# A two-block transformer with routed experts on one core: zeros of the later lists behind the late weights, last row of the first expert weights on TensorE, first loads planned, routing in fewer calls

## The chip, the core and the metric

One core of a Trainium2 chip runs the whole network in one launch. Its engines work side by side and each has a queue of its own: TensorE (PE, matrix products), VectorE (DVE), ScalarE (ACT), GpSimd (POOL), and SyncE (SP), whose queue here issues nearly all DMA transfers. The metric is the device time of one execution in microseconds.

## The reference

The input is x of 8 batches x 512 tokens x 128 features, float32. Six residual steps follow, each on a layer norm of x:

```python
x = x + 0.5 * experts(layernorm(x))        # mixture 1
x = x + attention(layernorm(x))            # 16 heads, rotary, causal
x = x + 0.5 * experts(layernorm(x))        # mixture 2, the same weights
x = x + 0.5 * quantised_linear(layernorm(x))
x = x + gated_scan_block(layernorm(x))
x = x + 0.5 * quantised_linear(layernorm(x))
```

The experts: a router picks for each token the two best of 8 experts; each is a 128 -> 512 -> 128 network with a ReLU, and the two results are summed with softmax weights:

```python
logits = x @ router_w + router_b
topk_scores, topk_idx = top_k(logits, 2)
gates = softmax(topk_scores)
for each expert e:  h = relu(x @ W1[e] + b1[e]);  acc += (h @ W2[e] + b2[e]) * gate_of(e)
```

## The kernel before

**Routed experts.** Each mixture works through the 8 batches in three phases (`ORDER`: mixture 1 on batches 0 and 1, then 2 to 4, then 5 to 7; then mixture 2 the same), so there are phases 0 to 5. A *unit* is one batch in one mixture (16 in all), a *tile* 128 tokens of it. For each unit, `prep` takes statistics (DVE), a root on GpSimd (line 1621), normalises into a ring of five buffers `zb` (ACT, line 1441), transposes (PE, line 777), makes logits (PE, line 765) and picks two experts (DVE). When all units of a phase are prepared, `route` counts on PE how many tokens each expert has, and DVE turns the counts into a place in a sorted list for each token (`pos`, line 1201) and an expert for each block of 128 places (`ei`, line 1205). `scat` writes each tile's rows into the list in DRAM (`z_scratch`), two indirect DMAs for a tile, issued by GpSimd (line 1651). As an expert's places are rounded up to blocks of 128, the list has places that no token fills, and all of it is set to zero ahead of the scatters. There are two lists, for even and odd phases: phase 0 uses 23 blocks (2,944 rows), later phases 31 (3,968 rows). For each block, SP loads 128 rows (`zin`, pairs of blocks, line 688) and the expert's first weights (`wload`, from a DRAM copy `w_scratch`, a ring of five, line 711); PE and ACT do `hid` and `res`, and the results go to `y_scratch`. `comb` gathers them back (GpSimd, line 1664) and DVE adds them to x (lines 1215 and 1218).

**Last row.** Layer norm makes the 128 features sum to zero, so the first weights are kept with their last row (feature 127) subtracted from the other rows, and the last row's place in the matrix is used for the bias. `w1` arrives with b1 in row 127, and a second array `wr` holds the last row of W1 repeated over 127 partitions (256 KB an expert). `split` subtracts the two on GpSimd (line 1630) and SP writes the result to `w_scratch` (line 678).

**The start.** `begin` issues ten loads in a fixed order ahead of everything: x of batch 0, `small`, `ident`, two router arrays, x of batch 1, `tri`, `mask`, `wt`, `bias`. Then come the sixteen loads of `sload`, the zeros for phase 0 (`FIRST_FILL`, three transfers), copies of the weights, x of the other batches, and in `late` nine arrays that are needed later. The zeros for the other list and for the rest of the first (`LATER_FILL`, five transfers, 4,992 rows) are issued in `zin` behind its sixth transfer:

```python
if n == 5:
    fill(LATER_FILL, l_zero)
```

`filled(w, f)` makes a phase above 0 wait for all five.

**What sets the order.** Each engine's queue is in order. `timetable()` lays all five queues out when the kernel is built: each stage has steps in `STAGES`, each with an engine, a cost and a delay until its result is there, `follows` gives dependencies between stages, and a forward pass takes at each point the step that can start first, ties going to the one with the longest way to the end. Eight passes are made and the best is kept. What stands in `begin` and in the two fills has no step of its own. `ROWS_APART` (2.2 us) is the least distance between two row moves of GpSimd (`scat` beyond phase 0, and `comb`); where other work on GpSimd does not fill the distance, `pause` adds a small operation (line 1642).

Of the kernel before, what the change touches and what calls it, by code (L numbers as in the profile page):

```python
# [15 lines left out]
NB = 8  # L16
S = 512
D = 128
NE = 8
# [50 lines left out]
LATER_FILL = pieces_of(0, PHASE[0].blocks * SB, SLOTS) + pieces_of(1, 0, SLOTS)  # L70
# [17 lines left out]
def lane_before(b):  # L88
# [83 lines left out]
ROWS_APART, ROWS_CALL = 2.2, 1.15  # L172
# [11 lines left out]
def follows(stage, u, k):  # L184

    if stage in ("first", "sload"):
        return []
    if stage == "xload":
        return [("sload", NE - 1, 0)]
    if stage == "late":  # L190
        return [("xload", NB - 3, 0), ("split", NE - 1, 1)]
    if stage == "split":
        return [("sload", u, 0)] if k == 0 else []
    if stage == "prep":
        if k == 0:
            return [("prep", u - 2, 9), ("heads", USES[u][1], 3) if USES[u][0] == 2 else ("xload", USES[u][1] - 2, 0)]
        if k == 3:
            return [("scat", last_tile(OF_UNIT[u - ZR]), 1)] if u >= ZR else []
        if k == 6:
            return [("first", 0, 0)]  # L200
        return [("route", OF_UNIT[u] - 1, 1)] if k == 9 else []
    if stage == "route":
        if k == 0:
            return [("prep", PHASE[u].unit + j, 9) for j in range(PHASE[u].units)] + [("first", 0, 1)]
        return [("comb", last_tile(u - 2), 2)] if u >= 2 else []
    if stage == "scat":
        return [("route", OF_TILE[u], 1)] if k == 0 else []
    if stage == "wload":
        return [("route", OF_BLOCK[u], 1), ("hid", u - WR, 0), ("split", NE - 1, 1)]
# [4 lines left out]
    if stage == "bias":  # L214
        return [("first", 0, 1)] if k == 0 else []
# [38 lines left out]
def network():  # L254


    counts = {"first": 1, "xload": NB - 2, "late": 1, "sload": NE, "split": NE, "wquant": 1, "prep": 2 * NB, "route": PHASES, "scat": NTILE,
# [61 lines left out]
def forward(plan, queues, before, left):  # L319
# [4 lines left out]
    while heads:  # L324
        best = None
        for key, at in heads.items():
# [10 lines left out]
            if moves_rows(stage, u, k):  # L337
# [9 lines left out]
        if moves_rows(stage, u, k):  # L347
            free["R"] = start + ROWS_APART
# [14 lines left out]
def backward(plan, queues, before, rows):  # L363
# [7 lines left out]
    while heads:  # L371
        best = None
        for key, at in heads.items():
# [6 lines left out]
            if moves_rows(*x):  # L380
# [5 lines left out]
        if moves_rows(*x):  # L386
            free["R"] = end + ROWS_APART
# [58 lines left out]
def build(nc, a, out):  # L446
    ctx = ExitStack()
    with ctx:
# [50 lines left out]
        small = sb("small", [128, SMALL + 22])  # L499
        spare = small[:, SMALL + 18:SMALL + 22]  # L500
# [4 lines left out]
        bias_in = lanes[0][0:3, 4:4 + NE + 1, :].rearrange("p e d -> p (e d)")  # L505
        hb3, mhalf, one8 = small[:, SMALL:SMALL + 3], small[:, SMALL + 4:SMALL + 8], small[:, SMALL + 8:SMALL + 16]
        rwt, rwr, rw0 = sb("rwt", [D, NE]), sb("rwr", [D, NE]), sb("rw0", [D, NE])
        o1, o2, cb = sb("o1", [128, TILES, 8]), sb("o2", [128, TILES, 8]), sb("cb", [128, TILES, 8], BF16)
        gate = sb("gate", [128, NB, 2, 4])
        rt = sb("rt", [128, 5, 8 * TILES])  # L510
# [18 lines left out]
        s_w, l_w2, l_bias = sem("s_w"), sem("l_w2"), sem("l_bias")  # L529
# [13 lines left out]
        p_split, p_pause = flow("p_split", "w"), flow("p_pause", "p")  # L543
# [5 lines left out]
        d_route = flow("d_route", "t i c n e s b b2 p m1 p1 m2 p2 pos k k2 ei")  # L549
# [75 lines left out]
        def last_row(n):  # L625

            return (flat(tb[1][2]), flat(tb[1][3]), flat(tb[1][4]), flat(tb[0][4]), ob[:, :], flat(hd), ab[0][:, :], ab[1][:, :])[n]

# [4 lines left out]
        def sync_program(e):  # L633
            w = Waits(e)

            def begin():
                e.dma_start(xs[:, 0, :, :], a["x"][0]).then_inc(l_x[0], 16)
                e.dma_start(small[:, 0:SMALL], a["small"]).then_inc(l_first, 16)
# [3 lines left out]
                e.dma_start(xs[:, 1, :, :], a["x"][1]).then_inc(l_x[1], 16)  # L642
# [14 lines left out]
            def late(_):  # L657
# [8 lines left out]
                e.dma_start(wout[:, :, :], a["wout"]).then_inc(l_late, 16)  # L666
                yield

            def sload(n):
                e.dma_start(P[:, n, :], a["w1"][n]).then_inc(l_raw[n], 16)  # L670
                e.dma_start(last_row(n), a["wr"][n]).then_inc(l_raw[n], 16)
                if n == NE - 1:
                    fill(FIRST_FILL, l_zero0)
                yield

            def split(n):
                w.wait_ge(*p_split.at(n, "w"))
                e.dma_start(wd[128 * n:128 * n + 128, :], P[:, n, :]).then_inc(s_w, 16)
                yield

            def zin(n):
# [8 lines left out]
                if n == 5:  # L690
                    fill(LATER_FILL, l_zero)
# [10 lines left out]
            def wload(u):  # L702
# [3 lines left out]
                if u == 0:  # L706
                    w.wait_ge(s_w, 16 * NE)
# [46 lines left out]
            begin()  # L754
            follow("S", {"sload": sload, "split": split, "xload": xload, "late": late, "wload": wload, "zin": zin, "res": res, "proj": proj, "stack": stack,
# [4 lines left out]
        def tensor_program(e):  # L760
# [19 lines left out]
            def prep(q):  # L780
# [12 lines left out]
                t.then_inc(*t_prep.step(q, "logits"))  # L793
                yield
# [254 lines left out]
            follow("P", {"prep": prep, "route": route, "zin": zin, "hid": hid, "res": res, "proj": proj,  # L1049
# [3 lines left out]
        def vector_program(e):  # L1053
# [112 lines left out]
            def route(f):  # L1166
# [3 lines left out]
                tot, inc, base, ps, m_ = (rt[:, i, :] for i in range(5))  # L1170
# [662 lines left out]
```

## Time and profile before

| | |
|---|---|
| runs | 977.0, 979.24, 981.04 us; median 979.24 |
| profiled execution | 978.61 us |
| its span, first to last instruction | 976.8 us |
| PE busy | 837.3 us (86%) |
| GpSimd busy | 666.3 us (68%) |
| DVE busy | 623.6 us (64%) |
| ACT busy | 550.1 us (56%) |
| DMA moved | 129.65 MB, mean 133 GB/s |
| mean granted TensorE clock | 0.949 |

The span starts with the first instruction, and all times in rows are counted from there. Busy shares are averages over stages that have different limits: the first 160 us hold most of the loads and the first two phases of experts, the middle mixes experts and attention, the last 160 us hold the tail of the quantised layers and the gated block.

### The profile page before, as it was taken

To read this page: it belongs to the slowest core of one execution; us is meant where nothing else is said; L and a number is where in the kernel's file an instruction comes from. 1 tells how busy PE (TensorE), PEld (TensorE's weight loads), DVE (VectorE), ACT (ScalarE), POOL (GpSimd) and SP (SyncE) were. 2 spreads that over 40 slices of the span, in tenths; PEclk is the share of its full clock that TensorE was granted. 3 is DMA by queue.
4 is the path that set the end of the run, shared out by engine and by line. 5 is a ranking of instruction groups with operands and counts; after the bars stand their busy time and mean duration, and the time that the engine had idled before them with its cause. 6 is when DMAs were issued, how large, how long until landed. Compare 5 with 4: busy or idle time off the path is not lost.

```text
span 976.8 us, 23169 instructions
## 1 busy us (share of the span) xinstructions
PE 837.3 (86%) x7489; PEld 615.0 (63%) x7489; DVE 623.6 (64%) x1918; ACT 550.1 (56%) x1221; POOL 666.3 (68%) x851
## 2 busy tenths in 40 slices
PE   2279568987999999999999999999997998757884
PEld 2279568963856576564557555668975997434553
DVE  7650016267589687789978977884435346597674
ACT  2234234436576767666766767677663556744751
POOL 6728996788894337888741897884599983786342
PEclk9999869998999999999999999999998999776897
DMA  8958446583844343453444353433532771110000
GB/s 316 331 209 237 126 130 182 172 225 105 232 141 120 98 136 111 139 157 97 136 116 134 89 152 111 127 92 99 170 111 90 218 219 41 35 28 33 1 11 32
DMA packets 117271, 129.65 MB, mean 133 GB/s; under 512 B 14883, under 2 KB 84643, under 8 KB 117030
## 3 DMA queue, kind: packets, MB, share of 16 engines
q1 hardware_dynamic: 108966, 111.39, 38.8%
q0 software_dynamic: 8192, 16.79, 5.9%
q8 instruction: 66, 1.08, 0.5%
q14 instruction: 47, 0.39, 0.1%
HBM read 87.37 MB, written 40.37 MB: 131 GB/s over the span
## 4 chain that ended last, share of the span: by engine, by line
PE 36%; POOL 34%; DVE 12%; issue 8%; ACT 6%; DMA 3%; SPq 1%; POOLq 0%; DVEq 0%; ACTq 0%
PE bank L765 32%; POOL small L1642 10%; POOL z_scratch L1651 8%; POOL yg L1664 7%; PE bank L777 4%; POOL P L1686 4%; DVE sm_m L1277 2%; DMA yg<-y_scratch,pos 2%; POOL sm_f L1621 1%; ACT P L1441 1%; ACT P L1523 1%; DVE xs L1215 1%; POOL ab L1674 1%; DMA z_scratch<-P 1%; DVE xs L1218 1%
## 5 line engine op out<-in xcount | busy, mean ns | idle before, releaser
L1277 DVE TENSOR_REDUCE sm_m<-bank 128x4 f32<-128x512 f32 (+2 forms) x320 | 204.8, 682 | 52.3 <-PE bank L765 49.6
L1523 ACT ACTIVATE P<-bank 128x512 f32<-128x512 f32 x320 | 173.8, 596 | 32.9 <-PE bank L765 27.3
L765 PE MATMUL bank<-w2r,hb 128*128 x1360 | 188.5, 283 | 0.0
L765 PE MATMUL bank<-zt,wt 128*128 128x128 f32 x1360 | 181.5, 284 | 4.3 <-ACT zt L1466 3.4
L1686 POOL TENSOR_SCALAR_AFFINE_SELECT P<-P 128x256 f32<-128x256 f32 (+1 forms) x320 | 116.1, 383 | 96.4 <-ACT P L1523 92.6
L765 PEld LDWEIGHTS bank<-zt,wt 128*128 128x128 f32 x1360 | 166.6, 197 | 13.4 <-issue 4.8
L1651 POOL DMA_INDIRECT z_scratch<-zb,pos x128 | 131.6, 1028 | 59.5 <-issue 24.6
L765 PEld LDWEIGHTS bank<-w2r,hb 128*128 128x128 f32 x1360 | 166.2, 193 | 2.6 <-issue 0.7
L1482 ACT ACTIVATE hb<-bank 128x512 f32<-128x512 f32 x170 | 100.9, 596 | 96.2 <-PE bank L765 83.3
L1642 POOL TENSOR_TENSOR small<-small 128x4 f32<-128x4 f32 x137 | 145.4, 1061 | 10.6 <-DVE pos L1201 7.2
L1664 POOL DMA_INDIRECT yg<-y_scratch,pos x128 | 130.6, 1020 | 23.7 <-issue 20.7
L765 PE MATMUL bank<-P,Va 128*16 128x512 f32 (+3 forms) x1024 | 91.7, 440 | 0.8 <-POOL P L1686 0.8
L1215 DVE SCALAR_TENSOR_TENSOR xs<-yg,gate,xs 128x128 f32<-128x128 f32 x64 | 33.1, 517 | 50.7 <-DMA yg<-y_scratch,pos 43.5
L765 PE MATMUL bank<-Ks,Qs 48*128 48x128 bf16 (+3 forms) x512 | 61.3, 303 | 2.9 <-DVE sm_m L1277 1.6
L765 PE MATMUL bank<-Qs,Ks 51*128 51x128 bf16 (+3 forms) x512 | 58.4, 304 | 5.4 <-ACT P L1523 2.0
L1466 ACT ACTIVATE zt<-bank 128x256 f32<-128x256 f32 x88 | 32.5, 372 | 34.7 <-PE bank L777 25.4
L1474 ACT ACTIVATE yt<-bank 128x256 f32<-128x256 f32 x88 | 32.8, 374 | 28.6 <-PE bank L765 24.7
L765 PE MATMUL bank<-mk 64*128 64x128 bf16 (+1 forms) x1024 | 48.6, 203 | 0.0
L765 PEld LDWEIGHTS bank<-mk 64*128 64x128 bf16 x1024 | 40.2, 95 | 12.9 <-issue 0.4
L777 PE MATMUL bank<-ident,zb 128*128 128x128 f32 x64 | 13.4, 346 | 39.6 <-ACT zb L1441 35.7
L1139 DVE MAX8 sm_p<-bank 128x8 f32<-128x8 f32 x64 | 6.1, 157 | 62.9 <-issue 33.4
L765 PE MATMUL bank<-bias,ones 128*128 (+1 forms) x186 | 44.8, 241 | 1.1 <-issue 0.8
(219 smaller groups left out, 1407.6 us busy)
## 6 DMA issues: line engine op xcount, KB each, us to landing
wt<-w_scratch SPq DMA_DIRECT2D x170, 256.0 KB
zin<-z_scratch SPq DMA_DIRECT2D x82, 128.0 KB
y_scratch<-yt SPq DMA_DIRECT2D x82, 128.0 KB
q_scratch<-qpart SPq DMA_DIRECT2D x48, 128.0 KB
k_scratch<-kpart SPq DMA_DIRECT2D x48, 128.0 KB
Ks<-k_scratch SPq DMA_DIRECT2D x64, 96.0 KB
Qs<-q_scratch SPq DMA_DIRECT2D x64, 96.0 KB
z_scratch<-P SPq DMA_DIRECT2D x6, 512.0 KB, 5.7
```

The costliest lines, as they stand in the source:

```text
L765: return e.matmul(o, lhs, rhs, start=start, stop=stop, **kw)
L777: t = e.transpose(o[:, j * 128:(j + 1) * 128], src[:, j, :], ident[:, :])
L1215: e.scalar_tensor_tensor(out=x, in0=yg[t % YR][:, 0, :], scalar=g[:, 0, :], in1=x, op0=ALU.mult, op1=ALU.add).then_inc(*d_comb.step(t, "y1"))
L1277: e.tensor_reduce(to, of, AX.X, ALU.max, negate=True).then_inc(*d_max.step(i, f"m{s_}"))
L1466: e.activation(flat(zt[n % ZH][:, 0:width, :]), shared("zin", n, 1)[:, 0:128 * width], ACT.Copy).then_inc(*a_zin.step(n, "z"))
L1474: e.activation(flat(yt[n % YW][:, 0:PAIRS[n][1], :]), shared("res", n, 0)[:, 0:128 * PAIRS[n][1]], ACT.Copy).then_inc(*a_res.step(n, "y"))
L1482: e.activation(flat(hb[u % HB][:, :, :]), shared("hid", u, 0), ACT.Relu).then_inc(*a_hid.step(u, "h"))
L1523: e.activation(P[:, (2 * i + s_) % PR, :], shared("scor", i, 0, s_), ACT.Exp, scale=SCALE).then_inc(*a_sc.step(i, f"e{s_}"))
L1642: e.tensor_tensor(spare, one8[:, 0:4], mhalf, ALU.pow).then_inc(*p_pause.step(n, "p"))
L1651: e.indirect_dma_start(zd[f % 2], bass.IndirectOffsetOnAxis(ap=pos[:, f % 2, k, i:i + 1], axis=0), zb[:, q % ZR, i % 4, :], None).then_inc ...
L1664: e.indirect_dma_start(yg[t % YR][:, k, :], None, yd[f % 2][0:SB * PHASE[f].blocks], bass.IndirectOffsetOnAxis(ap=pos[:, f % 2, k, i:i + 1 ...
L1686: e.affine_select(out=v, in_=v, compare_op=ALU.is_ge, fill=0.0, base=0, channel_multiplier=-1, pattern=pattern).then_inc(*p_sc.step(i, f"m ...
```

## The change

It has four parts, and the order of all queues is laid out anew, since the steps and their costs have changed.

1. **Zeros.** The five transfers of `LATER_FILL` are issued at the end of `late`, and those of phase 1's list come first among them. The `late` step's cost includes them, and the first scatter of phase 1 follows it in the plan.
2. **Last row.** `wr` is gone. PE multiplies W1 of each expert by a constant matrix `less` (the identity with -1 in row 127: it takes row 127 off the others), and ACT copies the result back to SBUF. b1 is written straight into `w_scratch` by a DMA of its own.
3. **First loads.** `begin` becomes a stage with six steps: x of batch 0; x of batch 1; `small`, `ident` and the router arrays; `tri`, `mask`, `wt` and `less`; `bias`; and an empty one. Other stages follow its steps. ACT runs one small Exp ahead of everything else (`early`). Phase 0's scatters count as row moves too, 1.35 us apart.
4. **Routing.** The two one-hot tables lie side by side in one tensor, and the two multiply and reduce pairs are one pair. `route` has a break behind `pos`, so that other work can stand between it and `ei`.

```diff
-LATER_FILL = pieces_of(0, PHASE[0].blocks * SB, SLOTS) + pieces_of(1, 0, SLOTS)
+LATER_FILL = pieces_of(1, 0, SLOTS) + pieces_of(0, PHASE[0].blocks * SB, SLOTS)
...
+    "begin": ("S0.9+2.6 S0.47+2.6<-1 S1.9+2.4<-1 S1.9+2.7<-1 S0.47+2.3<-1 S0.02+0.0<-1",
...
-    "sload": ("S0.95+6",
+    "sload": ("S0.47+4.5",
-    "split": ("G1.25 S0.52+4",
+    "split": ("P0.97+0.2 A0.6+0.15 S0.52+4",
+            [(0, 1)], 1),
-    "late": ("S6.8",
+    "late": ("S9.1+8",
-    "route": ("P0.2+0.2 D4.9+0.15",
+    "route": ("P0.2+0.2 D3.3+0.15 D1.1+0.15",
...
-ROWS_APART, ROWS_CALL = 2.2, 1.15
+ROWS_CLOSE, ROWS_APART, ROWS_CALL = 1.35, 2.2, 1.15
...
     if stage == "scat":
-        return [("route", OF_TILE[u], 1)] if k == 0 else []
+        return [("route", OF_TILE[u], 1)] + ([("late", 0, 0)] if OF_TILE[u] == 1 else []) if k == 0 else []
...
-            def begin():
+            def begin(_):
                 e.dma_start(xs[:, 0, :, :], a["x"][0]).then_inc(l_x[0], 16)
+                yield
+                e.dma_start(xs[:, 1, :, :], a["x"][1]).then_inc(l_x[1], 16)
+                yield
                 e.dma_start(small[:, 0:SMALL], a["small"]).then_inc(l_first, 16)
...
+                e.dma_start(less_last, a["less"]).then_inc(l_less, 16)
...
                 e.dma_start(wout[:, :, :], a["wout"]).then_inc(l_late, 16)
+                fill(LATER_FILL, l_zero)
                 yield
 
             def sload(n):
                 e.dma_start(P[:, n, :], a["w1"][n]).then_inc(l_raw[n], 16)
-                e.dma_start(last_row(n), a["wr"][n]).then_inc(l_raw[n], 16)
                 if n == NE - 1:
+                    e.dma_start(wd.rearrange("(e r) c -> e r c", r=128)[:, D - 1, :], a["b1"]).then_inc(s_w, 16)
                     fill(FIRST_FILL, l_zero0)
...
-                w.wait_ge(*p_split.at(n, "w"))
-                e.dma_start(wd[128 * n:128 * n + 128, :], P[:, n, :]).then_inc(s_w, 16)
+                w.wait_ge(*a_split.at(n, "w"))
+                e.dma_start(wd[128 * n:128 * n + D - 1, :], P[0:D - 1, n, :]).then_inc(s_w, 16)
...
-                if n == 5:
-                    fill(LATER_FILL, l_zero)
...
+            def split(n):
+                w.wait_ge(l_less, 16)
+                w.wait_ge(l_raw[n], 16)
+                o = take("split", n, 0, a_split.at(n, "w"))
+                mm(o, less_last, P[:, n, :], True, True).then_inc(*t_split.step(n, "w"))
+                yield
...
-                for k, oh in ((1, o1), (2, o2)):
-                    then(e.tensor_tensor(by_j(m_), oh[:, 0:T, :], by_j(ps), ALU.mult), f"m{k}")
-                    then(e.tensor_reduce(pf[:, k - 1, :], by_j(m_), AX.X, ALU.add), f"p{k}")
+                then(e.tensor_tensor(m_, oh[:, :, 0:T, :], by_j(ps).unsqueeze(1).to_broadcast([128, 2, T, 8]), ALU.mult), "m")
+                then(e.tensor_reduce(pf, m_, AX.X, ALU.add), "p2")
                 then(e.tensor_copy(pos[:, f % 2, :, 0:T], pf), "pos")
+                yield
...
+            def split(n):
+                w.wait_ge(*t_split.at(n, "w"))
+                e.activation(P[:, n, :], shared("split", n, 0), ACT.Copy).then_inc(*a_split.step(n, "w"))
+                yield
...
-            def split(n):
-                w.wait_ge(l_raw[n], 32)
-                e.tensor_tensor(P[:, n, :], P[:, n, :], last_row(n), ALU.subtract).then_inc(*p_split.step(n, "w"))
-                yield
```

## Rows read from the trace of the kernel before

**Rows 1.** Windows by stage; columns PE, PEld, DVE, ACT, POOL busy, clock, DMA share, GB/s
```profile
0.00:61.00 61.00, 19.51 (x84) 16.66 (x85) 41.94 (x232) 16.43 (x39) 36.61 (x41) 1.00 0.79 280
...
112.00:134.00 22.00, 4.22 (x21) 3.76 (x20) 3.19 (x32) 2.83 (x7) 19.93 (x20) 0.53 0.16 51
...
160.00:820.00 660.00, 630.21 (x6298) 451.69 (x6299) 453.03 (x1280) 410.76 (x876) 465.32 (x655) 0.99 0.48 137
```

**Rows 2.** Tile view of z_scratch on GpSimd, 27 to 54 us
```profile
L1651 POOL DMA_INDIRECT z_scratch<-zb,pos x16: 957/962/1334, 27.8 to 52.0; - x16
```

**Rows 3.** Timeline of GpSimd, 27 to 172 us: start, duration, line, operation, idle before
```profile
27.81 1.22 POOL L1651 DMA_INDIRECT z_scratch<-zb,pos  x1 [6.95 <-DVE pos L1201]
...
51.99 1.03 POOL L1651 DMA_INDIRECT z_scratch<-zb,pos  x1 [0.20 <-issue]
...
72.05 1.04 POOL L1651 DMA_INDIRECT z_scratch<-zb,pos  x1 [14.04 <-DMA z_scratch<-P]
...
127.49 1.03 POOL L1664 DMA_INDIRECT yg<-y_scratch,pos  x1 [0.19 <-issue]
...
169.84 1.25 POOL L1642 TENSOR_TENSOR small<-small 128x4 f32<-128x4 f32 x1 [7.19 <-DVE pos L1201]
```

**Rows 4.** Timeline of PE in the expert blocks of phases 0 and 1
```profile
106.91 1.06 PE L765 MATMUL bank<-zt,wt 128*128 128x128 f32 x8
...
134.21 2.13 PE L765 MATMUL bank<-zt,wt 128*128 128x128 f32 x9
```

**Rows 5.** Timeline of SyncE, DMA issues, 30 to 68 us
```profile
31.95 4.78 SPq L711 DMA_DIRECT2D wt<-w_scratch  x5
...
43.37 0.48 SPq L666 DMA_DIRECT2D wout<-in_wout  x1
...
61.75 4.92 SPq L651 DMA_DIRECT2D z_scratch<-P  x5
```

**Rows 6.** Timeline of DVE: bias step, statistics of unit 2, routing of phase 1
```profile
22.55 1.40 DVE L1085 SCALAR_TENSOR_TENSOR tb<-bias,small,tb 3x1152 f32<-3x1152 bf16 x1
...
31.35 0.85 DVE L1100 BATCH_NORM_STATS2 sm_p<-xs 128x6 f32<-128x128 f32 x4
...
60.27 0.25 DVE L1200 TENSOR_REDUCE rs<-rt 128x12 f32<-128x96 f32 x1
60.55 0.18 DVE L1201 CAST pos<-rs 128x24 uint32<-128x24 f32 x1
```

**Rows 7.** Windows of 2 us, all engines (columns as in rows 1)
```profile
24.00:26.00 2.00, 0.00 (x0) 0.00 (x0) 1.74 (x8) 0.00 (x0) 0.00 (x0) 1.00 1.06 408
...
50.00:52.00 2.00, 1.22 (x7) 1.18 (x6) 0.00 (x0) 0.60 (x1) 1.77 (x3) 1.00 0.47 163
```

**Rows 8.** DMA view, 0 to 60 us: total, and one of the last-row loads
```profile
DMA packets 9401, 17.07 MB, mean 285 GB/s; under 512 B 1459, under 2 KB 3507, under 8 KB 9270
...
ob<-in_wr SPq DMA_DIRECT2D x1, 256.0 KB, 5.9
```

**Rows 9.** Timeline of all engines, 5 to 22 us
```profile
5.21 1.02 POOL L1621 TENSOR_TENSOR sm_p<-sm_p,small 128x4 f32<-128x4 f32 x1 [2.33 <-DVE sm_p L1110]
...
7.74 1.28 ACT L1441 ACT_TABLE_LOAD   x1 [7.74 <-DVE sm_p L1115]
...
9.03 3.18 ACT L1441 ACTIVATE zb<-xs,sm_p 128x127 f32<-128x127 f32 x8
...
13.41 0.60 ACT L1455 ACTIVATE pb<-bank 128x512 f32<-128x512 f32 x1 [0.73 <-PE bank L777]
...
18.28 2.58 POOL L1630 TENSOR_TENSOR P<-P,ab 128x512 f32<-128x512 f32 x2
...
19.89 1.00 DVE L1154 TENSOR_SCALAR gate<-gate 128x4 f32<-128x4 f32 x1
...
21.84 0.17 DVE L1154 TENSOR_SCALAR gate<-gate 128x4 f32<-128x4 f32 x1
```

**Rows 10.** Waits, 134 to 820 us: who waited for whom, total us, times, longest
```profile
POOL P L1686 <- ACT P L1523: 92.6, 81, 9.6
```

More of the change, by code:

```diff
@@ L184, in follows @@
 def follows(stage, u, k):
-    if stage in ("first", "sload"):
+    if stage == "begin":
         return []
+    if stage == "first":
+        return [("begin", 0, 2 + k)]
+    if stage == "sload":
+        return [("begin", 0, 5)]
+    if stage == "wquant":
+        return [("begin", 0, 3)] if k == 0 else []
     if stage == "xload":
@@ L214, in follows @@
     if stage == "bias":
-        return [("first", 0, 1)] if k == 0 else []
+        return [("first", 0, 1), ("begin", 0, 4)] if k == 0 else []
     if stage == "res":
@@ L254, in network @@
 def network():
-    counts = {"first": 1, "xload": NB - 2, "late": 1, "sload": NE, "split": NE, "wquant": 1, "prep": 2 * NB, "route": PHASES, "scat": NTILE,
+    counts = {"begin": 1, "first": 1, "xload": NB - 2, "late": 1, "sload": NE, "split": NE, "wquant": 1, "prep": 2 * NB, "route": PHASES, "scat": NTILE,
               "bias": 1,
@@ L282, in network, with moves_rows, apart @@
     return plan, queues, before, after
-def moves_rows(stage, u, k):
-    return k < 2 and (stage == "scat" and OF_TILE[u] > 0 or stage == "comb")
+def moves_rows(stage, k):
+    return k < 2 and stage in ("scat", "comb")
+def apart(stage, u):
+    return ROWS_CLOSE if stage == "scat" and OF_TILE[u] == 0 else ROWS_APART
 def pauses(rows):
@@ L346, in forward @@
         free[engine] = start + steps[k][1]
-        if moves_rows(stage, u, k):
-            free["R"] = start + ROWS_APART
+        if moves_rows(stage, k):
+            free["R"] = start + apart(stage, u)
         done[stage, u, k] = free[engine] + steps[k][2]
@@ L385, in backward @@
         free[key[2]] = left[x] = end + plan[x[0]][0][x[2]][1]
-        if moves_rows(*x):
-            free["R"] = end + ROWS_APART
+        if moves_rows(x[0], x[2]):
+            free["R"] = end + apart(x[0], x[1])
         del known[key]
@@ L706, in wload @@
                 if u == 0:
[L707 removed]
+                    w.wait_ge(s_w, 16 * (NE + 1))
                 if u >= WR:
@@ L752, in mxb @@
                 yield
-            begin()
-            follow("S", {"sload": sload, "split": split, "xload": xload, "late": late, "wload": wload, "zin": zin, "res": res, "proj": proj, "stack": stack,
+            follow("S", {"begin": begin, "sload": sload, "split": split, "xload": xload, "late": late, "wload": wload, "zin": zin, "res": res, "proj": proj, "stack": stack,
                          "mrow": mrow, "mxb": mxb})
@@ L1047, in gated @@
                 yield
-            follow("P", {"prep": prep, "route": route, "zin": zin, "hid": hid, "res": res, "proj": proj,
+            follow("P", {"prep": prep, "split": split, "route": route, "zin": zin, "hid": hid, "res": res, "proj": proj,
                          "maxi": maxi, "mrow": mrow, "scor": scor, "val": val, "heads": heads, "wquant": wquant,
@@ L1611, in gated @@
                     yield
-            follow("A", {"prep": prep, "zin": zin, "hid": hid, "res": res, "proj": proj, "mrow": mrow,
+            w.wait_ge(*d_init.at(0, "half"))
+            e.activation(early, mhalf, ACT.Exp)
+            follow("A", {"prep": prep, "split": split, "zin": zin, "hid": hid, "res": res, "proj": proj, "mrow": mrow,
                          "scor": scor, "val": val, "heads": heads, "wquant": wquant, "mxa": mx(0), "mxb": mx(1), "gated": gated})
```

56 lines of the change are left out of this document (31 added, 25 removed).

## Prediction

> **What bounds the kernel now.** I read the windows by stage first [rows 1]. From 160 to 820 us TensorE (PE) is busy 630 of 660 us: there the order is good, and since PE's work is fixed, whatever reaches 160 earlier should leave 820 earlier. PE's idle time to be won lies ahead of that: 41.5 us in the first 61, and 17.8 us between 112 and 134. The change works on these two. Next I read GpSimd's own timeline, since in this part the chain of waits runs through it. The 16 row scatters of phase 0 run from 27.81 to 53.0; the first of phase 1 starts at 72.05, after GpSimd had stood still for 14.04 us waiting for zeros. From there to the first gather of phase 0 at 127.49 lie 24 scatters without a gap, 2.31 us each with the pause between them [rows 3]. PE finished phase 0's 23 expert blocks at about 112, had next to nothing to do, fell towards the lower of its two clock levels (a mean of 0.53 over 112 to 134, where 0.50 is 1.2 GHz) [rows 1], and took up phase 1's blocks at 134.21, behind the last scatter; nine matmuls there took 2.13 us where eight had taken 1.06 [rows 4]. So this stretch is timed by the moment at which phase 1's scatters can start; call it T1.
>
> T1 needs three things. The places: the routing's `pos` is written at 60.55 to 60.73 [rows 6]. GpSimd: free of phase 0's scatters at 53.0. The zeros: their five transfers are issued from 61.75 to 66.67, because they stand in SyncE's (SP's) queue behind the sixth `zin` [rows 5], and GpSimd's wait for them ends at 72.05. The zeros are last, by 11.3 us.
>
> **Zeros behind the late weights.** The last late weight is issued at 43.37 to 43.85 [rows 5]; now the five fills (4,992 rows of 512 B, 2.56 MB) follow at once. When do they land? A full DMA moves 408 GB/s [rows 7]; the fills cost 6.3 us, and the eight last-row loads that go (8 x 256 KB, 2.10 MB [rows 8]) give back 5.1. Two orders are possible, since SP's queue is laid out anew. If five `wload`s still stand ahead of `late`: they began at 31.95 in the trace, behind the copies of the weights to DRAM; minus 5.1 is 26.8; the engines then stayed loaded until about 51 [rows 7], 19 us; plus 6.3 gives **52**. If `late` stands ahead of the `wload`s (it waits for none of them, and phase 1's scatters now hang on it), the DMA engines never pause: 17.07 MB in 0 to 60 [rows 8], less 0.8 for six `zin`s, less 2.1, plus 2.6 is 16.8 MB, at 0.408 per us and from 3 us on about **44**. The zeros are there between 44 and 52. The 4.92 us of fills between `zin` 5 and the next `wload` leave SP's queue there; I count nothing for that.
>
> **The start, up to the first scatter.** ScalarE's (ACT's) first normalisation started at 9.03, behind a table load (1.28 us) that now runs ahead, and that one behind VectorE (DVE), held in order until x1 had landed. The first root was done at 6.23; with x1 second in SP's queue and the table there, a start at 6.5 follows: 2.5 us [rows 9]. On DVE, five small operations of the first two preparations took longer while GpSimd ran its 1.3 us subtractions, one of them 1.00 us against 0.17 two microseconds later [rows 9]; the five together lost 2.8 us, and the subtractions go to PE. The 1.40 us bias step [rows 6] stood between the counting matmul and the routing, 0.9 us of it in the way. The routing's two pairs of multiply and reduce (0.25 us each and a gap of 0.04) become one pair of double size: 0.5 us. Together 6.7. Against it stand eight splits on PE: the nearest row is four f32 blocks of 128 columns in 1.06 us [rows 4], so 1.0 us each, 8 us where PE is idle for 41; and eight copies on ACT at 0.60 [rows 9], 4.8 us of 44 idle. What is not covered is a split standing ahead of a preparation's matmuls: none up to three of them, 0 to 3 us; I take 1.2, one of them or so. First scatter at 27.8 - 5.5 = **22.3**. The 16 calls with four roots between them took 24.2 us from first to last start [rows 3], so the last starts at **46.5**.
>
> A page of the Trainium skill speaks against this. The row: these calls took from 957 to 1334 ns, median 962 [rows 2], and the longest were the first three, beside DVE's routing and bias work. The Trainium skill, SBUF — State Buffer, "Who interferes with whom", has it that GpSimd and a DVE operation that takes the shared port pair block each other for a whole instruction. By that page, with DVE at work beside all 16, each could cost 1334: some 5 us more in all, and a T1 of about 53. No row here shows more than three such calls, so I stay with 24.2.
>
> **Places of phase 1.** From the statistics of unit 2 (31.35) to `pos` (60.73) a chain through all engines takes 29.4 us [rows 6]. Unit 2 was late because its x is issued behind sixteen weight loads; now eight stand ahead, so it lands by some 18, and the statistics start when DVE is through with route 0, say 22.5. 22.5 + 29.4 - 0.5 = **51.4**. Lower bound: the end of phase 0's scatters, 47.5. Upper bound: only the routing is shorter, 60.2. So T1 = 51, set by the places and no longer by the zeros: phase 1's scatters start **21 us** earlier.
>
> **What follows.** 24 calls of 2.31 end at 106.5, where the first gather stands. PE starts phase 0 when its scatters have landed, 5.5 us earlier (55.5), works some 51 us and is done at 106.5; its next blocks come 21 us earlier (113), so its gap shrinks from 22 us to about 7. If the clock then stays high, what it lost after the gap comes back, 0 to 4 us; I count 0. The routings of phases 2 to 5 gain 0.5 us each only where GpSimd waits for them, as at 169.84 [rows 3]; that is inside the rounding.
>
> **The sum.** The profiled execution took 978.61 us (976.8 of span and 1.8 around it). 978.6 - 21 = 957.6; the median of the runs is 979.24, 0.6 above the profiled one: **958**.
>
> **Rivals.**
> *The places don't move* (0.16). The preparations of units 2 to 4 stay tied up behind scatters in GpSimd's queue, or the zeros behind expert weights. T1 = 60, 12 us gained: 967. For it: 29.4 us is a long chain, and its order is new. Against: all that it needs comes earlier.
> *More than the shift* (0.14). The splits hidden, T1 = 48, the clock stays up: 24 + 4 gained, 951.
> *The new order gives much back* (0.07). Every queue is laid out anew. PE's idle time from 160 to 820 is 30 us [rows 1]; half as much again takes 15: 973.
> *Slower* (0.04). Row moves and the masks of attention share GpSimd's queue. There GpSimd waited for ACT 81 times, 92.6 us in all, the longest 9.6 [rows 10]. If the new order puts row moves behind such long waits while PE has nothing else, each costs PE up to 9.6: two take 19 of the 21, three make it 8 slower, 987. It decides from the third. For it: such waits exist. Against: today all of them together leave PE only 30 us idle.
>
> **Chances.** Main case 0.59, its own range 952 to 965. Half a per cent, 4.9 us, is about what a measurement of this kernel can tell from no change, so faster is under 974.3. Main case, places unmoved and more than the shift make 0.89, half of the giving back 0.03: faster 0.92. Same 0.04, slower 0.04. The range goes down to 946 (the lower case with some room) and up to 972 (T1 at 60 with a loss in order) and leaves about 0.15 out.
>
> **What would show it.** First scatter of phase 0 at 21 to 24. Zeros of the later lists landed before 53. First scatter of phase 1 at 48 to 54, released by `pos` or by GpSimd's own queue and not by `z_scratch<-P`. First gather at 104 to 109 instead of 127.49. PE's gap before phase 1's blocks under 12 us. Then 160 to 820, shifted by 20, as full as now. It is wrong if the later scatters wait for zeros again, if the splits hold up the first preparations by more than 3 us, or if PE's idle time behind the start grows by over 10 us.

## The result, and the profile after

| | before | after |
|---|---|---|
| median, us (runs) | 978.38 (977.0 to 981.04; 4) | 1039.13 (1038.33 to 1041.15; 4) |
| ratio to before, 95% interval | | 1.0621 (1.0592 to 1.0649) |
| span of the profiled execution, us | 976.8 | 1036.6 |
| first scatter of phase 0, us | 27.81 | 26.26 |
| first scatter of phase 1 (T1), us | 72.05 | 124.14 |
| first gather, us | 127.49 | 183.38 |
| span minus T1, us | 904.8 | 912.5 |

The change makes the kernel 61 us slower; 958 was forecast. T1 went 52.1 us later instead of 21 earlier, and what lies behind it grew by 7.7: together 59.8, the growth of the span. The windows by stage answer to [rows 1], with one more, 61 to 112 (columns as there):

```profile
0.00:61.00 61.00, 25.20 (x85) 17.29 (x85) 38.51 (x231) 21.94 (x50) 26.95 (x33) 0.74 0.40 138
61.00:112.00 51.00, 0.00 (x0) 0.00 (x0) 0.00 (x0) 0.00 (x0) 0.00 (x0) 0.50 0.30 111
160.00:820.00 660.00, 623.16 (x6172) 440.48 (x6171) 449.39 (x1289) 401.42 (x859) 481.83 (x668) 0.98 0.48 135
```

In the second row no compute engine does anything for 51 us (the last three columns are the granted clock, the share of the DMA engines and GB/s). GpSimd's timeline, which answers to [rows 3], names what it waited for:

```profile
26.26 1.54 POOL L1677 DMA_INDIRECT z_scratch<-zb,pos  x1 [18.68 <-DVE pos L1224]
...
51.64 0.96 POOL L1677 DMA_INDIRECT z_scratch<-zb,pos  x1 [0.30 <-issue]
54.98 1.04 POOL L1652 TENSOR_TENSOR sm_p<-sm_p,small 128x4 f32<-128x4 f32 x1 [2.38 <-DVE sm_p L1133]
124.14 1.03 POOL L1677 DMA_INDIRECT z_scratch<-zb,pos  x1 [68.12 <-DMA z_scratch<-P]
```

The zeros again, 68 us late, though no `zin` stands ahead of them now. SP's timeline (answering to [rows 5]) shows what does:

```profile
13.84 3.47 SPq L672 DMA_DIRECT2D xs<-in_x  x5
17.36 70.55 SPq L697 DMA_DIRECT2D w_scratch<-P  x8
87.95 10.09 SPq L676 DMA_DIRECT2D w2r<-in_w  x1
98.09 0.42 SPq L677 DMA_DIRECT2D wqk<-in_wqk  x1
...
103.77 9.45 SPq L669 DMA_DIRECT2D z_scratch<-P  x5
```

The eight copies of the split weights to DRAM hold SP for 70.55 us, and the load behind them for 10.09 more. The chain of waits up to T1 takes them one by one:

```profile
24.45 10.53 SPq L697
...
35.02 11.48 SPq L697
...
57.45 10.12 SPq L697
...
87.95 10.09 SPq L676
...
112.11 11.28 DMA z_scratch<-P
```

And windows of the same stretch show the load of the DMA engines (last two columns), to compare with the window in which the fills and the first `wload`s run:

```profile
40.00:60.00 20.00, 4.40 (x18) 3.36 (x18) 12.83 (x85) 5.64 (x15) 10.94 (x11) 0.50 0.15 55
60.00:88.00 28.00, 0.00 (x0) 0.00 (x0) 0.00 (x0) 0.77 (x2) 0.00 (x0) 0.50 0.07 26
104.00:125.00 21.00, 0.00 (x0) 0.00 (x0) 0.00 (x0) 0.00 (x0) 0.86 (x1) 0.50 0.84 296
```

A share of 0.07 of sixteen engines is about one engine (1/16 is 0.06), and it moves 26 GB/s. The copy is `wd[128 * n:128 * n + D - 1, :] <- P[0:D - 1, n, :]`: 127 rows of 2 KB, 260 KB, where the kernel before wrote 128. At 26 GB/s that is 10.0 us, and 8 of them from 17.36 on end at 97.4: SP is free at 98.04. 127 is a prime number.

The Trainium skill, DMA: Bandwidth & Descriptors, section "Why a DMA increments its semaphore by 16 and not by 1", has the rule: a transfer is laid on the largest number k of engines, at most 16, that divides the slowest dimension of both its sides, and its own example is 127 partitions, k = 1. It names an exception, some direct copies issued by GpSimd, which take all 16. The trace agrees with the first part (0.07 of sixteen, 26 GB/s); both parts are tried below.

### The profile page after: what moved, and what is told of

Its sections match the earlier page's. It is cut to its first block, busy times and chain, and to the rows that moved or that the text cites. A ratio compares the mean times of both kernels' runs of the same rounds, so it can differ in the third digit from the quotient of the medians.

```text
span 1036.6 us, 23203 instructions
## 1 busy us (share of the span) xinstructions
PE 850.6 (82%) x7505; PEld 620.3 (60%) x7505; DVE 619.9 (60%) x1906; ACT 553.9 (53%) x1230; POOL 667.9 (64%) x850
## 4 chain that ended last, share of the span: by engine, by line
PE 48%; POOL 21%; DVE 10%; SPq 9%; issue 5%; ACT 4%; DMA 2%; POOLq 0%; DVEq 0%; ACTq 0%
PE bank L781 44%; POOL z_scratch L1677 7%; POOL small L1668 7%; SPq L697 6%; PE bank L793 5%; DVE sm_m L1301 2%; POOL yg L1690 2%; POOL P L1712 1%; DMA z_scratch<-P 1%; ACT P L1552 1%; SPq L676 1%; POOL sm_f L1652 1%; SPq L669 1%; POOL ab L1700 1%; DVE xs L1242 1%
## 5 line engine op out<-in xcount | busy, mean ns | idle before, releaser
L1712 POOL TENSOR_SCALAR_AFFINE_SELECT P<-P 128x256 f32<-128x256 f32 (+1 forms) x320 | 118.2, 385 | 88.6 <-ACT P L1552 84.4
L1668 POOL TENSOR_TENSOR small<-small 128x4 f32<-128x4 f32 x144 | 152.3, 1057 | 3.2
L781 PE MATMUL bank<-P,Va 128*16 128x512 f32 (+3 forms) x1024 | 97.7, 436 | 2.1 <-POOL P L1712 2.1
L793 PE MATMUL bank<-ident,zin 128*128 128x128 f32 x170 | 35.3, 295 | 72.8 <-DMA zin<-z_scratch 72.0
L793 PEld LDWEIGHTS bank<-ident,zin 128*128 128x128 f32 x170 | 21.2, 149 | 78.7 <-DMA zin<-z_scratch 72.2
L781 PE MATMUL bank<-Qs,Ks 51*128 51x128 bf16 (+3 forms) x512 | 58.9, 301 | 2.2 <-DVE sm_m L1301 1.1
L1239 DVE SCALAR_TENSOR_TENSOR xs<-yg,gate,xs 128x128 f32<-128x128 f32 x64 | 24.9, 390 | 50.6 <-DMA yg<-y_scratch,pos 50.4
L1652 POOL TENSOR_TENSOR sm_f<-sm_f,small 128x4 f32<-128x4 f32 x24 | 25.3, 1055 | 38.6 <-DVE sm_f L1133 38.3
```

The lines of the kernel that those rows point to most:

```text
L781: return e.matmul(o, lhs, rhs, start=start, stop=stop, **kw)
L793: t = e.transpose(o[:, j * 128:(j + 1) * 128], src[:, j, :], ident[:, :])
L1652: return e.tensor_tensor(rs_, ve, mhalf, ALU.pow)
L1668: e.tensor_tensor(spare, one8[:, 0:4], mhalf, ALU.pow).then_inc(*p_pause.step(n, "p"))
L1712: e.affine_select(out=v, in_=v, compare_op=ALU.is_ge, fill=0.0, base=0, channel_multiplier=-1, pattern=pattern).then_inc(*p_sc.step(i, f"m ...
```

## The experiments

The theory: the row count of this one copy costs the 61 us, through SP's queue. Its rivals: the copies wait for the splits on PE and ACT (a new wait, not a slow transfer); or the new order of the queues is the cause. A second question stands behind it: what is the rest of the change worth?

All kernels, each beside runs of the kernel before on the same chip (medians of those 976.3 to 978.4). "Released by" is what the wait ahead of T1 ended with. T1 and "span - T1" are of the one profiled execution, and the runs of one kernel lie up to 9 us apart (o2: 965.32 to 974.64), so single microseconds of the last column mean little.

| kernel | median, us | ratio (95%) | T1 | released by | span - T1 |
|---|---|---|---|---|---|
| before | 978.38 | 1 | 72.05 | zeros | 904.8 |
| after | 1039.13 | 1.0621 (1.0592 to 1.0649) | 124.14 | zeros | 912.5 |
| f1, after, 112 + 15 rows | 971.66 | 0.9939 (0.9918 to 0.9960) | 58.94 | `pos` | 910.0 |
| b1, before, 127 rows | 1044.9 | 1.0686 (1.0639 to 1.0733) | 141.34 | zeros | 902.3 |
| d4, after, 124 + 3 rows | 976.09, one run | | 61.32 | zeros | 913.1 |
| d2, after, 122 + 5 rows | 997.76, one run | | 82.36 | zeros | 913.6 |
| l1, after, a ladder of counts | 979.75, one run | | 64.93 | zeros | 913.1 |
| g1, after, GpSimd issues | 979.24 | 1.0023 (1.0004 to 1.0042) | 58.42 | `pos` | 919.7 |
| z1, before, zeros moved | 968.96 | 0.9924 (0.9895 to 0.9954) | 61.60 | `pos` | 905.4 |
| z2, f1, zeros moved back | 983.42 | 1.0064 (1.0037 to 1.0091) | 72.04 | zeros | 910.4 |
| m1, z1 and the start's edits | 968.72 | 0.9919 (0.9898 to 0.9939) | 61.61 | zeros | 904.5 |
| s2, f1, splits behind route 0 | 976.97 | 0.9998 (0.9973 to 1.0022) | 56.24 | `pos` | 917.2 |
| o1, f1, SLACK 0.11 | 978.39 | 1.0006 (0.9983 to 1.0029) | 60.81 | `pos` | 918.7 |
| o2, f1, SLACK 0.09 | 971.27 | 0.9938 (0.9916 to 0.9961) | 59.11 | `pos` | 910.3 |

**f1: the copy in two parts.** 112 is 7 x 16, 15 is 15 x 1; everything else, the order too, is as in after.

```diff
-                e.dma_start(wd[128 * n:128 * n + D - 1, :], P[0:D - 1, n, :]).then_inc(s_w, 16)
+                e.dma_start(wd[128 * n:128 * n + 112, :], P[0:112, n, :]).then_inc(s_w, 16)
+                e.dma_start(wd[128 * n + 112:128 * n + D - 1, :], P[112:D - 1, n, :]).then_inc(s_w, 16)
```

> The changed kernel with one edit: each copy of 127 rows of expert weights to DRAM is cut into 112 and 15 rows. Theory one (the loss is the shape of this transfer: a transfer of 127 rows is carried by one DMA engine, 10.1 us each at 25 GB/s, and SP stands behind it): each copy's issue is under 1 us, SP issues the late weights before 35 us instead of 88, the first scatter of phase 1 starts at 48 to 56 us instead of 124.1, and the time is near 958 us. Rival (SP's queue is badly laid out, or ScalarE's copies and TensorE's splits are late, and the copies only wait for them): little changes, 1020 us or more.

SP's timeline: sixteen issues of at most 0.55 us where eight took 70.55, and the fills start at 31.06 instead of 103.77.

```profile
17.45 0.43 SPq L697 DMA_DIRECT2D w_scratch<-P  x1
17.93 0.55 SPq L698 DMA_DIRECT2D w_scratch<-P  x1
...
25.61 0.39 SPq L676 DMA_DIRECT2D w2r<-in_w  x1
...
31.06 3.87 SPq L669 DMA_DIRECT2D z_scratch<-P  x5
```

T1 falls by 65.2 us and the median by 67.5. The splits and their waits are all still there, and so is the order: both rivals fall as causes of the slowdown. The rest of this expectation missed: T1 is 58.94 and not 48 to 56, the time 971.66 and not near 958; the part on the prediction says why. GpSimd's timeline shows who releases T1 now, the places and not the zeros:

```profile
55.27 1.04 POOL L1653 TENSOR_TENSOR sm_p<-sm_p,small 128x4 f32<-128x4 f32 x1 [2.39 <-DVE sm_p L1134]
58.94 1.14 POOL L1678 DMA_INDIRECT z_scratch<-zb,pos  x1 [2.63 <-DVE pos L1225]
```

**b1: the kernel before with 127 rows.** Nothing of the change but the count; the last row of each of the eight follows in one small transfer.

```diff
-                e.dma_start(wd[128 * n:128 * n + 128, :], P[:, n, :]).then_inc(s_w, 16)
+                e.dma_start(wd[128 * n:128 * n + D - 1, :], P[0:D - 1, n, :]).then_inc(s_w, 16)
+                if n == NE - 1:
+                    e.dma_start(wd.rearrange("(e r) c -> e r c", r=128)[:, D - 1, :], P[D - 1:D, 0:NE, :]).then_inc(s_w, 16)
```

> The kernel before with one edit: its eight copies of expert weights to DRAM carry 127 rows instead of 128, and one small transfer of 8 rows brings the last rows behind them. Theory one (shape): each of the eight issues takes about 10 us on SP, the first expert weights come some 65 us later, and the time is 1035 to 1050 us though nothing else of the change is in it. Rival (the loss needs the new order or the split on TensorE): within 2 us of the kernel before, 979.

68 us slower than before (1044.9 against 977.09 on the same chip), by the count alone. Its SP timeline has one more thing: an `xs` load behind a copy takes 10.09 us to issue (the first of the three that take 11.20 together) and 11.28, and a transfer of eight rows 10.46. What stands in the queue behind such a copy pays as well, whatever it is.

```profile
15.32 40.51 SPq L678 DMA_DIRECT2D w_scratch<-P  x5
55.87 11.20 SPq L654 DMA_DIRECT2D xs<-in_x  x3
67.11 11.38 SPq L678 DMA_DIRECT2D w_scratch<-P  x2
78.53 11.28 SPq L654 DMA_DIRECT2D xs<-in_x  x1
89.86 0.64 SPq L678 DMA_DIRECT2D w_scratch<-P  x1
90.54 10.46 SPq L680 DMA_DIRECT2D w_scratch<-P  x1
```

**d2 and d4: other divisors.** As f1, with 122 + 5 rows (122 = 2 x 61) and 124 + 3 (124 = 4 x 31).

```diff
-                e.dma_start(wd[128 * n:128 * n + 112, :], P[0:112, n, :]).then_inc(s_w, 16)
-                e.dma_start(wd[128 * n + 112:128 * n + D - 1, :], P[112:D - 1, n, :]).then_inc(s_w, 16)
+                e.dma_start(wd[128 * n:128 * n + 122, :], P[0:122, n, :]).then_inc(s_w, 16)
+                e.dma_start(wd[128 * n + 122:128 * n + D - 1, :], P[122:D - 1, n, :]).then_inc(s_w, 16)
```

> The changed kernel with each copy cut into 122 and 5 rows. By the same rule 122 uses 2 engines: 5.1 us each, 41 us for eight, the DMA at 50 GB/s, the late weights issued at 55 to 60 us, the first scatter of phase 1 at 80 to 88 and the time near 1000 us. If even numbers are spread well, it is as with 112 and 15, 972 us.

> The changed kernel with each copy cut into 124 and 3 rows. If the rows are spread over the largest number of engines up to 16 that divides them, 124 uses 4: 254 KB at 4 x 25 GB/s is 2.5 us each, 20 us for eight, of which what exceeds SP's own issue delays SP: the late weights are issued at 35 to 40 us instead of 26, the DMA moves some 100 GB/s in that stretch. If only numbers near a prime or odd numbers cost, it is as with 112 and 15.

Lines of SP's timeline, of d2 and then of d4; from the second or third copy on the time stands at the small transfer behind the large one:

```profile
19.01 5.08 SPq L698 DMA_DIRECT2D w_scratch<-P  x1
...
24.51 4.76 SPq L698 DMA_DIRECT2D w_scratch<-P  x1
...
51.87 4.57 SPq L698 DMA_DIRECT2D w_scratch<-P  x1
56.49 0.37 SPq L676 DMA_DIRECT2D w2r<-in_w  x1
```

```profile
19.89 1.86 SPq L698 DMA_DIRECT2D w_scratch<-P  x1
...
32.69 2.18 SPq L698 DMA_DIRECT2D w_scratch<-P  x1
34.91 0.37 SPq L676 DMA_DIRECT2D w2r<-in_w  x1
```

From copy to copy: (87.95 - 24.45) / 6 = 10.6 us for 127 rows in after, (51.87 - 19.01) / 6 = 5.5 for 122, (32.69 - 19.89) / 5 = 2.6 for 124. Times 1, 2 and 4 that is 10.6, 11.0 and 10.2: the price goes with the largest divisor up to 16, as the Trainium skill's rule in DMA: Bandwidth & Descriptors ("Why a DMA increments its semaphore by 16 and not by 1") has it, and not with the bytes, which differ by 4%. Both are single runs, and the largest power of two in these counts (1, 2, 4) would fit them as well; l1 tells the two apart.

**l1: a ladder in one kernel.** The eight copies take 112, 126, 121, 120, 119, 124, 122 and 127 rows, each with its rest in a second transfer.

```diff
-                e.dma_start(wd[128 * n:128 * n + D - 1, :], P[0:D - 1, n, :]).then_inc(s_w, 16)
+                r, at = (112, 126, 121, 120, 119, 124, 122, 127)[n], 128 * n
...
+                if r < D - 1:
+                    e.dma_start(wd[at + r:at + D - 1, :], P[r:D - 1, n, :]).then_inc(s_w, 16)
```

> The changed kernel with the eight copies cut differently: 112, 126, 121, 120, 119, 124, 122 and last 127 rows, each followed by what is left of 127. If a transfer is spread over the largest number of engines up to 16 that divides its rows, these use 16, 14, 11, 15, 7, 4, 2 and 1 engines, so their durations from issue to landing alone would be as 254 KB over that many times 25 GB/s: about 0.6, 0.7, 0.9, 0.7, 1.4, 2.5, 5 and 10 us plus the fixed part of about 2 us, and only the last would hold SP for long. If it is odd numbers of rows that cost, 121, 119 and 127 are slow alike and 126, 124, 122 fast. If it is any number that is not 128, all are slow. Time: some 10 to 20 us above the version with 112 and 15 rows.

SP's timeline: the copies of 121, 119 and 127 rows, each with what is issued behind it.

```profile
19.51 0.30 SPq L703 DMA_DIRECT2D w_scratch<-P  x1
19.84 0.33 SPq L715 DMA_DIRECT2D w_scratch<-P  x1
...
22.14 0.50 SPq L707 DMA_DIRECT2D w_scratch<-P  x1
22.68 0.36 SPq L715 DMA_DIRECT2D w_scratch<-P  x1
...
26.93 0.26 SPq L713 DMA_DIRECT2D w_scratch<-P  x1
27.23 11.67 SPq L676 DMA_DIRECT2D w2r<-in_w  x1
```

As a ladder of prices it can't be read: with one copy of each kind the issues don't wait for their own transfer (0.26 us for 127 rows). It shows two things. A single 127-row copy stops SP at the next transfer, not at its own; the copy of 122 rows just ahead of it may have a part in the 11.67 us. And odd counts are not slow as such: 121 = 11 x 11 and 119 = 7 x 17 hold nothing for 10 us, and all copies and rests up to the 127 rows are issued within 9.6 us (17.35 to 26.93), where two copies on one engine would take 20 by themselves. So neither "odd" nor "the largest power of two", 1 for both, is the rule; the largest divisor up to 16 (11 and 7) is the one of the three that fits. The time, 979.75, is 8 us above f1 and not 10 to 20, in one run.

**g1: the same 127 rows from GpSimd's queue.** The issue moves from SP to GpSimd, with a semaphore of its own; the queues are laid out anew for it.

```diff
-    "split": ("P0.97+0.2 A0.6+0.15 S0.52+4",
+    "split": ("P0.97+0.2 A0.6+0.15 G1.1+4",
...
+            def split(n):
+                w.wait_ge(*a_split.at(n, "w"))
+                e.dma_start(wd[128 * n:128 * n + D - 1, :], P[0:D - 1, n, :]).then_inc(s_wg, 16)
+                yield
```

> The changed kernel with the 127-row copies issued by GpSimd, whose queue stood idle until 26 us, instead of SP. If only SP's issue spreads 127 rows badly, these copies take 1 us each on GpSimd and land together by some 30 us, and the time is near that of the version with 112 and 15 rows, within 5 us. If one engine carries them from this queue too, they land at 10 us each, by 100 us, and the first expert weights wait for them: 1020 to 1045 us, though SP is free.

GpSimd's timeline, and two windows of all engines (the last column is GB/s):

```profile
17.11 0.78 POOL L1658 DMA_DIRECT2D w_scratch<-P  x1 [9.44 <-ACT P L1483]
...
24.39 0.53 POOL L1658 DMA_DIRECT2D w_scratch<-P  x1 [0.47 <-ACT P L1483]
```

```profile
20.00:22.00 2.00, 2.00 (x6) 0.86 (x5) 1.90 (x7) 1.48 (x3) 1.34 (x3) 1.00 1.03 397
22.00:24.00 2.00, 1.46 (x6) 0.33 (x3) 1.67 (x6) 1.34 (x3) 1.26 (x3) 1.00 1.08 454
```

The same copy costs 0.53 to 0.78 us here. SP's own loads fill the DMA engines in these windows, so the windows alone don't show how the copies are spread; but the first `wload`, which waits for all eight, is issued at 36.21 (36.56 in f1), where one engine would have needed until about 100. So of the two queues tried 127 rows are slow from SP's alone, as the exception in the Trainium skill's rule has it. T1 (58.42) is near f1's; yet the end is 7.6 us later than f1's, outside of the 5 that had been allowed. The last column of the table says where: 9.7 us behind T1, in another order of the queues.

**z1: the zeros alone, in the kernel before.** Order and everything else kept; only the five fills move.

```diff
                 e.dma_start(wout[:, :, :], a["wout"]).then_inc(l_late, 16)
+                fill(LATER_FILL, l_zero)
                 yield
...
-                if n == 5:
-                    fill(LATER_FILL, l_zero)
```

> The kernel before with the zeros alone moved: the five fills are issued behind the late weights instead of behind the sixth zin, and every queue keeps its order. Theory (the prediction's first step): the zeros land before 53 us, GpSimd waits for the places instead (60.7), phase 1's scatters start at 61 to 62 instead of 72.05, 10 to 11 us earlier, and since the middle is full on TensorE all of it arrives: 966 to 970 us. Rival: later waits take most of it back, 974 or more.

```profile
57.56 1.04 POOL L1620 TENSOR_TENSOR sm_p<-sm_p,small 128x4 f32<-128x4 f32 x1 [3.96 <-DVE sm_p L1109]
61.60 1.07 POOL L1650 DMA_INDIRECT z_scratch<-zb,pos  x1 [3.01 <-DVE pos L1200]
...
70.83 1.04 POOL L1620 TENSOR_TENSOR sm_p<-sm_p,small 128x4 f32<-128x4 f32 x1 [3.54 <-DVE sm_p L1109]
```

T1 comes 10.4 us earlier, up to `pos`, which has hardly moved (60.55 before, 61.14 here); the scatters then run ahead of the preparations, and a root waits 3.54 us. The expectation that the zeros land before 53 was missed: the fills are issued from 42.74 to 47.10 and take 10.3 to 12.4 us to land, so the last are there at 57 to 59, only some 2 us ahead of the places. The first gather is 7.0 earlier (120.51), the median 7.3 (976.29 to 968.96).

**z2: the zeros back in f1.** The reverse edit on f1, order kept.

```diff
-                fill(LATER_FILL, l_zero)
...
+                if n == 5:
+                    fill(LATER_FILL, l_zero)
```

> The changed kernel with copies of 112 and 15 rows and with the five fills put back behind the sixth zin, every queue in the same order. Theory: the sixth zin is issued at 63, so the zeros land at 72 to 74, phase 1's scatters start there instead of at 58.9, and the time is 10 to 15 us above the version with 112 and 15 rows (971.7), 982 to 987 us. Rival: the zeros are hidden anyway in this order, within 4 us of 971.7.

T1 at 72.04, released by `z_scratch<-P` after 15.75 us; 13.1 us of T1 make 13.5 of span and 11.8 of the medians, about 1:1.

**m1: the start's edits on top of z1.** `x1` second in SP's queue, the table load ahead, the routing's two pairs as one; no split on PE, the order of before.

```diff
                 e.dma_start(xs[:, 0, :, :], a["x"][0]).then_inc(l_x[0], 16)
+                e.dma_start(xs[:, 1, :, :], a["x"][1]).then_inc(l_x[1], 16)
...
+                then(e.tensor_tensor(m_, oh[:, :, 0:T, :], by_j(ps).unsqueeze(1).to_broadcast([128, 2, T, 8]), ALU.mult), "m")
+                then(e.tensor_reduce(pf, m_, AX.X, ALU.add), "p2")
...
+            e.activation(early, mhalf, ACT.Exp)
```

> The kernel before, every queue in its old order, with three of the change's four parts: zeros behind the late weights, x of batch 1 second and ScalarE's table loaded ahead, the two routing pairs as one. GpSimd keeps the subtractions, and the copies keep 128 rows. Theory: on top of moving the zeros alone (969.0) the first normalisation starts at 6.6 instead of 9.0, the first scatters some 2 to 3 us earlier, the first scatter of phase 1 at 59 instead of 61.6, and all of it arrives: 965 to 967 us, the fastest of all. Rival: DVE and the bias step hold phase 0's routing where it was, T1 stays at 61 and the time at 969.

The first scatter starts at 27.00 (z1: 28.43), `pos` of phase 1 is written at 59.35 (z1: 61.14), 1.8 earlier; but T1 stays:

```profile
61.61 1.03 POOL L1653 DMA_INDIRECT z_scratch<-zb,pos  x1 [4.43 <-DMA z_scratch<-P]
```

The zeros are last again (their fills are issued from 45.12 on, 2.4 us later than in z1), and 968.72 equals z1's 968.96: the expected 59 and 965 to 967 us were missed. Two conditions stood within some 2 us of each other, so an edit of one alone buys nothing.

**s2: the splits out of the first preparations' way.** f1 with the splits planned behind the first routing's matmuls, and the late loads no longer behind them.

```diff
-        return [("xload", NB - 3, 0), ("split", NE - 1, 2)]
+        return [("xload", NB - 3, 0)]
...
-        return [("sload", u, 0), ("begin", 0, 3)] if k == 0 else []
+        return [("sload", u, 0), ("begin", 0, 3), ("route", 0, 0)] if k == 0 else []
```

> The changed kernel with copies of 112 and 15 rows, its eight splits put behind the first routing's matmuls on TensorE, and the late weights no longer behind the last split. Theory (TensorE's splits and ScalarE's copies of them hold up the first two preparations): the places of phase 0 come at 21 to 23 us instead of 26.4, the first scatter of phase 1 starts at 54 to 56 instead of 58.9, and the time is 3 to 5 us below 971.7, give or take the order. Rival: the splits cost nothing at the start, and T1 stays at 58 to 59.

```profile
22.58 1.56 POOL L1678 DMA_INDIRECT z_scratch<-zb,pos  x1 [15.04 <-DVE pos L1225]
```

The first scatter is 4.0 us earlier than f1's, T1 2.7 earlier, and the end 5.3 later (medians) where 3 to 5 less was expected: 7.2 us more behind T1.

**o1 and o2: near ties broken otherwise.** f1 with the bound below which the planner calls two starts equal changed from 0.1 to 0.11 and 0.09. No work and no cost differs.

```diff
-SLACK = 0.1
+SLACK = 0.11
```

> The changed kernel with copies of 112 and 15 rows, and the planner's tie margin SLACK 0.11 instead of 0.10: the same work in another order, and the start nearly the same. If the order that the planner happens to find is worth several us, the time differs from 971.7 by 3 to 8 us in either direction with the first scatter of phase 1 still at 58 to 60. If the orders are equally good, it is within 2 us.

> The changed kernel with copies of 112 and 15 rows, and the planner's tie margin SLACK 0.09 instead of 0.10: a further order of the same work. Four orders of it so far ended 971.7, 977.0, 978.4 and 979.2 with phase 1's first scatter between 56.2 and 60.8. If the order is worth several us by itself this one falls between 968 and 982 without following its T1; if the differences so far came from T1, its time is 912.5 to 914.5 us behind its own T1, as the 971.7 is.

978.39 and 971.27, against f1's 971.66. So an order drawn anew can move this kernel by 7 us (o1), more than f1 has over before (5.4); 1.9 of the 6.7 us are o1's later T1, and the other 4.9 by the medians lie behind it. o2 says nothing for a spread: its T1 and its time are f1's.

## Why the prediction was wrong

**The step that failed: "Zeros behind the late weights"**, 44 to 52 forecast, 123.4 measured (112.11 + 11.28). That step counted the bytes that go and come, and the issues of `late` and of the fills; it took the eight copies that stand ahead of both in SP's queue as unchanged. Their diff line changes 128 rows to 127, and that term was missing from the sum: 8 x 10.1 = 81 us of SP's queue. f1 removes it (67.5 us back), b1 alone brings it (68 us). That is less than 81 because in f1 the places come last: its fills are issued from 31.06 to 34.93 and land 9.9 to 12.8 us after issue, by 47 at the latest, 12 us ahead of T1. So without the term this step's 44 to 52 holds in the new order. With the missing term "slower" would have been the forecast, and neither the rival priced at 987 nor any other of mine was this mechanism. No row of the trace before shows a 127-row copy; but the line was in the diff, and a changed shape is a changed instruction.

**With that term gone, was the rest right?** f1 is the change as I had costed it. It gave 971.66, inside the range at its upper end; the main case, 958, fails there too, on three terms:

*First scatter, 22.3 forecast, 26.55 in f1 (26.26 in after).* Two of the gains came: the first normalisation at 6.55 (6.5 forecast), the routing's pair in 0.29 + 0.29 us. One did not: the 1.40 us bias step still stands just ahead of the routing (21.32 in f1, 17.70 in s2). The splits were mis-sized. I took 1.0 us each and one of them in the way. PE's weight loads in after (two for each split):

```profile
15.02 0.34 PEld L781 LDWEIGHTS bank<-P,tb 128*128 128x128 f32 x1 [0.52 <-issue]
15.88 0.34 PEld L781 LDWEIGHTS bank<-P,tb 128*128 128x128 f32 x1 [0.52 <-issue]
...
18.99 0.19 PEld L781 LDWEIGHTS bank<-P,tb 128*128 128x128 f32 x1 [0.24 <-issue]
19.42 0.19 PEld L781 LDWEIGHTS bank<-P,tb 128*128 128x128 f32 x1 [0.24 <-issue]
```

The halves come 0.86 us apart and later 0.43: 1.7 us for a split at first, 0.9 at the end. My row had been one at the higher pace [rows 4]. The trace before could have told: four transposes there take 1.09 us at 10.77, 1.11 at 37.86 and 1.12 at 56.10, as long as at 129.30 (1.11), where the granted clock reads 0.50. The splits stand ahead of the routing's counting matmul (22.42), and DVE waited 2.96 us for an exponential that ACT had among its copies. s2, with the splits behind, scatters at 22.58: the splits cost 4.0 us and not 1.2 (over the 3 us that the forecast had set as a sign of being wrong), which is 2.8 of the 4.25 us missed. The other 1.5 lie in the gains, since without splits the forecast's sum gives 21.1 and s2 has 22.58.

*T1, 51 forecast, 58.94 in f1.* Of the 7.9 us, 4.5 come from the start: DVE takes up unit 2's statistics at 26.96 in f1 (22.5 forecast, 22.98 in s2). Most of the rest is the chain from there to `pos`: 26.96 to 58.65 is 31.7, where I had kept 28.9. The 16 calls and their roots took 25.4 (24.2 forecast). The zeros were not last: right, in f1.

*What follows.* That T1's gain reaches the end was right in the main: 13.1 gives 13.5 of span and 11.8 of the medians (z2 against f1). From z1 it is less sure: 10.4 gives 9.8 of span but 7.3 of the medians, and 3.5 are gone by the first gather, where scatters wait for preparations (58.9 us behind T1; 55.4 in before). But "then 160 to 820, shifted by 20, as full as now" failed: 626.25 us of PE in f1 against 630 [rows 1], in the same window of 160 to 820. Behind T1 the kernels with the order of before take 902.3 to 905.4 us, whether T1 is 61 or 141; those with a recomputed one 910.0 to 919.7. Medians minus T1 make the same two groups, 903.6 to 907.4 and 911.4 to 920.8. m1 has the work of f1 behind T1, but for the small pause operations, in the old order, and takes 904.5: the order is what is left. I had this as a rival ("The new order gives much back", 15 us) at 0.07; in the runs it happened to every recomputed order, by 5 to 15 us. Which pair of instructions in which queue costs it stays open: after loses 3.8 us between T1 and the first gather, some 2 up to the last phase's first gather and 2 behind it, so it is in no one place, and the first of these is no loss of the order alone, since z1 loses as much there in the old one.

In spans, f1 is 976.8 - 13.1 + 5.2 = 968.9: 13.1 us won up to T1 and 5.2 lost behind it. Both are read off f1, so the sum divides the difference and does not check it.

**The rivals.** "The places don't move" is nearest to f1: `pos` moved by 2.1 us only (60.55 to 58.47), 967 forecast plus the order. The caution on the shared port, that all 16 scatters could cost 1.33 us, did not come: they took 1.54, 1.24 and 1.11 beside DVE's bias and statistics, and 0.95 to 1.03 otherwise. The Trainium skill's rule in SBUF — State Buffer ("Who interferes with whom") has a call wait for a DVE operation that takes the port pair; with most of them at 0.96 it can bear on the few first ones at most; that it is what made those longer was not tried.

**What beats both kernels:** z1 (968.96) and m1 (968.72), 0.8% under before: the zeros' place alone, in the old order.

## What to carry to other kernels

Factor the row count of each DMA that a diff touches, a count that falls by one above all: here 128 to 127 made a 0.4 us issue a 10 us one and cost 68 us by itself, and splitting it into 112 + 15 gave 67.5 back. Price the whole queue ahead of a moved transfer, not only what is moved. And where an order is computed, measure one edit at a time in the old order, and count the spread of orders (7 us here, by a tie bound alone) before crediting an edit with a gain of that size.

## What the runs showed of the hardware

- From SP a 260 KB copy of 127 rows moved at 26 GB/s with a DMA share of 0.07, about one engine of sixteen (10.1 us); 122 rows took 5.5 us, 124 took 2.6 (one run each). 112 + 15 rows took about 0.9 us of the issuing queue, and 127 issued by GpSimd 0.5 to 0.8. 121 and 119 rows did not hold up the queue (l1).
- The wait falls on the next transfer of that queue, related or not: 10.09 us on `w2r` in after, 11.67 in l1, 10.09 and 11.28 on `xs` and 10.46 on eight rows in b1.
- The granted clock reads 1.00 in all of 0 to 20 us in after, while PE's weight loads there come at half the later pace (0.86 and 0.43 us apart), the ratio of the levels 1.2 and 2.4 GHz. After PE's idle stretch the column reads 0.50. In before it reads 1.00 from 0 to 70 us, while four transposes take 1.09 to 1.12 us up to 56.10, as they do at 129.30, where it reads 0.50. So ahead of its first change the column did not tell PE's pace here; the durations did.
